# A vision tower on one core: GpSimd's norm-shift row waits for VectorE's logits of the next group

## The chip, the cores and the metric

The kernel runs on one core of a Trainium2 chip. TensorE does the matmuls, VectorE, ScalarE and GpSimd the elementwise work, and SP issues most of the loads and stores; each engine has its own instruction stream, and the streams meet only through semaphores. The metric is the device time of one execution in microseconds. Before the change it is 1238.99 us, the median of three runs (1238.18 to 1242.41).

## The reference

The input is 64 images of 224x224 with three channels, cut into 16x16 patches: 64 x 196 tokens, 256 numbers each after the first product. Then come three steps.

```python
h = patches(x) @ W.T + b                       # tokens, 64 x 196 x 256
h = h + ssm(layernorm(h))                      # x_t = A*x_{t-1} + B u_t ; y = C x + D u
h = h + encoder(layernorm(h))
# encoder, with L = 64 images as the attention axis and 4 heads of 64:
y1 = ln(x + mha(x), g1, be1)
y2 = ln(y1 + moe(y1), g2, be2)
# moe: 8 experts, one per token (argmax of softmax(y1 @ wg)), capacity S // 8,
# a dropped token gets 0; expert = two linear layers of 256 -> 1024 -> 256
```

The two layers of an expert have no nonlinearity between them, so the kernel folds them into one 256x256 product per expert.

## The kernel before

It has three stages behind one another. The first turns patches into tokens, scans them and writes two arrays to HBM. The second, where the change is, does the attention, the first norm and the choice of the expert, and scatters each token's row into a bin of its expert in HBM. The third reads the bins in pairs of 128 rows, applies the expert and the second norm, and scatters the result to the output.

The second stage works on 49 groups of 256 tokens (four positions times 64 images). Every engine has a `step(k)`, a list of stages in a fixed order, each for the group that has come so far: TensorE, for instance, turns group k's input, and in the same step projects group k-3. Steps 6 to 47 run in a loop of six per round, the rest is written out. A wait on a count such as `Q["zg"], m.n() + 1` means that the named result of group m is there.

What the change touches is GpSimd's `y1` (line 1090): it adds the shift of the first norm, be1, to the scaled rows zg and writes the first half of the row that is to be scattered. GpSimd's step is, in this order: `centre(k)` (tm and dz, the logits without their scale, lines 1099 and 1103), `send(k-2)` (two copies into the row, lines 1117 and 1118, the slot, line 1122, and two scatter DMAs, line 1128), `rstd(k)` (ve_z and rs_z, the reciprocal deviation, lines 1086 and 1088), `y1(k-1)` (line 1094), and `count(k-1)` (lines 1110 and 1111).

VectorE's step has thirteen stages. Those that matter here, in order: softmax of group k-2 (mx and ss, lines 1169 and 1171), `normalise(k-2)` (es, rinv and en, lines 1177 to 1182), `shift(k-4)` (nm_z = minus mean times rs_z, line 1195), `logits(k-4)` (two instructions, line 1216), `x_lo(k)` (x2l, the low half of the turned input, line 1157), `gates(k-5)`, `gate_sum(k-3)` (b_lg, line 1209), `residual(k-3)` (z, line 1191), `top_logit(k-4)`, `scaled(k-4)` (zg, line 1201) and `expert(k-4)` (the one-hot row, lines 1225 to 1235). The indices are VectorE's own: when VectorE forms the shift of a group, GpSimd has just made that group's rs_z.

ScalarE makes x2h (line 1054) ahead of x2l, and zn (line 1038) behind nm_z. TensorE's step is: turn the attention weights (line 1347), keys, scores (line 1369), weights times values (line 1397), ranks (lines 1379 to 1383), queries, values, turn the next input (line 1297), and project (lines 1336 and 318). Line 318 is a helper for all products of split float32 numbers; keys and queries write the tiles that the profile calls b.

Of the kernel before, what the change touches and what calls it, by code (L numbers as in the profile page):

```python
# [26 lines left out]
NG = S // G  # L27
# [53 lines left out]
def wait(eng, sem, value, most=None):  # L81

    if isinstance(value, int):
        if most is not None:
            value = min(value, most)
        if value <= 0:
            return
    eng.wait_ge(sem, value)


def apart(eng, passed):


    eng.sem_inc(passed, 1)  # L94


def run(eng, step, first, last, lo, hi, u=2):

    for c in range(first, lo):
        step(At(0, c, u))  # L100
    with eng.Fori(0, (hi - lo) // u) as t:
        for c in range(u):
            step(At(t, lo + c, u))
    for c in range(hi, last):
        step(At(0, c, u))


def build(nc, xt, w_tok, b_tok, log_a, w_b, b_b, w_c, b_c, w_d, b_d, log_dt, w_in, b_qk, b_v, w_o, b_o,
# [4 lines left out]
    with ExitStack() as ctx:  # L113
        def sb(name, shape, dt=F32, c=ctx):
            return c.enter_context(nc.sbuf_tensor(name, shape, dt))

        def sem(name):
            return ctx.enter_context(nc.semaphore(name))
# [45 lines left out]
        with ExitStack() as pre:  # L164
# [34 lines left out]
            @blk.sync  # L199
            def _(sp):  # L200
                for i, (off, src, stride) in enumerate(weights):
                    if stride:
                        src_v = src.rearrange("p (t c) -> p t c", t=FT)
                    else:
                        src_v = src
                    sp.dma_start(columns(wf, off, src, stride), src_v).then_inc(w_loaded[i], 16)
                for i in range(2):
                    sp.dma_start(xf[:, i, :], xt[i]).then_inc(x_loaded[i], 16)
# [688 lines left out]
        with ExitStack() as pb_:  # L897
# [18 lines left out]
            tm, dz, logit = (sb("b_" + n, [P, 2, NE], F32, pb_) for n in ("tm", "dz", "logit"))  # L916
# [27 lines left out]
            Q = {s: sem("b_" + s) for s in names}  # L944
# [131 lines left out]
            @blk.gpsimd  # L1076
            def _(pool):
                g = nc.gpsimd
                g.iota(tix_i[:], [[1, TILES]], base=0, channel_multiplier=0).then_inc(tiota, 1)

                def rstd(m):
                    wait(pool, Q["zsq"], m.n() * 2 + 2)
                    wait(pool, Q["zn"], m.n() * 2)
                    wait(pool, Q["logit"], m.n() * 2)
                    apart(pool, passed["pool"])
                    g.tensor_scalar(ve_z[:], sq[:], 1.0 / D, EPS, ALU.mult, ALU.add).then_inc(Q["zve"], 1)
                    wait(pool, Q["zve"], m.n() + 1)
                    g.tensor_tensor(rs_z[:], ve_z[:], mhalf[:], ALU.pow).then_inc(Q["zrs"], 1)

                def y1(m):  # L1090
                    p = m.slot(2)
                    wait(pool, Q["zg"], m.n() + 1)
                    wait(pool, scattered[p], m.turn(2) * 32)
                    g.tensor_tensor(rows[:, p, :, 0:D], zg[:], r_be1.unsqueeze(1).to_broadcast([P, 2, D]),
                                    ALU.add).then_inc(Q["y1"], 1)

                def centre(m):
                    wait(pool, Q["lg"], m.n() + 1)
                    g.tensor_tensor(tm[:], lg[:, :, NE:NE + 1].to_broadcast([P, 2, NE]),
                                    g_sum.unsqueeze(1).to_broadcast([P, 2, NE]), ALU.mult).then_inc(Q["tm"], 1)  # L1100
                    wait(pool, Q["tm"], m.n() + 1)
                    wait(pool, Q["logit"], m.n() * 2)
                    g.tensor_tensor(dz[:], lg[:, :, 0:NE], tm[:], ALU.add).then_inc(Q["dz"], 1)

                def count(m):

                    wait(pool, Q["order_ps"], m.n() + 1)
                    for s in range(2):
                        wait(pool, Q["acc"], m.n() * 2 + s)
                        g.tensor_tensor(oh_acc[:], oh_acc[:], oh[:, s, :], ALU.add).then_inc(Q["acc"], 1)  # L1110
                    g.tensor_copy(oh_all[:, bass.ds(m.n() * 2, 2), :], oh[:]).then_inc(Q["ohcopy"], 1)

                def send(m):
                    p = m.slot(2)
                    wait(pool, r_loaded[p], (m.turn(2) + 1) * 32)
                    apart(pool, passed["pool"])
                    g.tensor_copy(rows[:, p, :, OFF_S], s_tab[:, bass.ds(m.n() * 2, 2)]).then_inc(Q["scopy"], 1)
                    g.tensor_copy(rows[:, p, :, OFF_I].bitcast(I32),
                                  s_int[:, bass.ds(m.n() * 2, 2)]).then_inc(Q["scopy"], 1)
                    wait(pool, Q["slot"], m.n() + 1)  # L1120
                    apart(pool, passed["pool"])
                    g.tensor_copy(slot_i[:, p, :], slot_f).then_inc(Q["slot_i"], 1)  # L1122
                    wait(pool, Q["slot_i"], m.n() + 1)
                    wait(pool, Q["scopy"], m.n() * 2 + 2)
                    wait(pool, Q["gate"], m.n() + 1)
                    apart(pool, passed["pool"])
                    for s in range(2):
                        g.indirect_dma_start(bins, bass.IndirectOffsetOnAxis(ap=slot_i[:, p, s:s + 1], axis=0),  # L1128
                                             rows[:, p, s, :], None).then_inc(scattered[p], 16)

                def step(k):
                    for m, stage in ((k, centre), (k.back(2), send), (k, rstd),
                                     (k.back(1), y1), (k.back(1), count)):
                        if m.valid(NG):
                            stage(m)

                run(pool, step, 0, NG + 2, 6, 48, FOLD)
# [593 lines left out]
```

## Time and profile before

| | before |
|---|---|
| median of 3 runs, us | 1238.99 |
| profiled execution, span, us | 1244.9 |
| TensorE matmul, busy us (share) | 1098.2 (88%) |
| TensorE weight load | 1030.7 (83%) |
| VectorE | 1047.0 (84%) |
| ScalarE | 723.4 (58%) |
| GpSimd | 782.7 (63%) |

The profiler took one execution, and the span is its time from the first to the last instruction; the page names no other time for it. The busy shares are means over three stages with different limits. The second stage lies between about 550 and 1030 us of the span. Matmuls overlap in the array, so the busy time of a matmul says little about a gap; the idle time ahead of a weight load does. The row of an instruction gives its start, its duration, engine, line, output and inputs, and in brackets how long the engine sat idle before it and what released it. An instruction that was held inside the engine shows as a long one and not as idle time.

### The profile page before, as it was taken

What the parts mean: (1) busy time and instruction counts of PE and PEld (TensorE: products, weight loads), DVE (VectorE), ACT (ScalarE), POOL (GpSimd) and SP (SyncE); (2) the same over time, 40 slices, a digit from 0 to 9 for tenths busy, and PEclk for the clock granted to TensorE, in tenths of its full rate; (3) what the DMA queues carried; (4) which work ended last, traced back from release to release, by engine and by line L of the source; (5) the groups of instructions that cost most, each with busy time, mean ns of one, the idle gap of its engine ahead of it and who ended that gap; (6) DMA issues with size and microseconds to landing.
All of it is one profiled execution on the core that took longest, in us unless ns stands there. A gap on an engine that the chain in (4) does not pass through costs nothing. (4 is left out here: it accounts for less than half of the span.)

```text
span 1244.9 us, 35881 instructions
## 1 busy us (share of the span) xinstructions
PE 1098.2 (88%) x11008; PEld 1030.7 (83%) x11009; DVE 1047.0 (84%) x2829; ACT 723.4 (58%) x1616; POOL 782.7 (63%) x1055
## 2 busy tenths in 40 slices
PE   1899999999999999879899999999999957877873
PEld 0899999999999999868899999999999855666662
DVE  5397888888899999845789999999999957999997
ACT  3355556565656566526577777777777722444442
POOL 1366767666667677411466767676767660787777
PEclk9999999999999999979999999999999978999997
DMA  7444636363555555241433333333333327777772
GB/s 206 141 145 128 207 116 214 109 220 107 170 150 161 161 162 145 79 128 75 138 121 115 122 118 119 115 121 118 119 118 118 103 102 215 212 227 221 227 222 75
DMA packets 97646, 182.79 MB, mean 147 GB/s; under 512 B 12351, under 2 KB 62785, under 8 KB 96258
## 3 DMA queue, kind: packets, MB, share of 16 engines
q1 hardware_dynamic: 82820, 141.02, 38.1%
q0 software_dynamic: 13312, 39.75, 8.7%
q10 hardware_dynamic: 1440, 1.07, 0.3%
q8 instruction: 42, 0.69, 0.2%
q14 instruction: 32, 0.26, 0.1%
HBM read 115.04 MB, written 67.80 MB: 147 GB/s over the span
## 5 line engine op out<-in xcount | busy, mean ns | idle before, releaser
L559 POOL TENSOR_TENSOR xl<-xf,xh 128x512 fp32r<-128x512 f32 x141 | 189.4, 1371 | 171.3 <-ACT xh L472 171.3
L318 PE MATMUL ps_h<-wh,xh 128*128 128x256 f32 x588 | 166.1, 283 | 4.9 <-DVE xl L707 4.9
L318 PE MATMUL ps_h<-wh,xl 128*128 128x256 f32 x588 | 166.5, 283 | 0.0
L318 PE MATMUL ps_h<-wl,xh 128*128 128x256 f32 x588 | 166.1, 283 | 0.0
L1538 POOL DMA_INDIRECT out<-res,c_idx x106 | 123.0, 1160 | 53.0 <-issue 38.0
L1672 PE MATMUL c_ps_y<-w,yt 128*128 x424 | 114.0, 397 | 40.0 <-ACT c_py L1502 36.0
L1128 POOL DMA_INDIRECT bins<-rows,slot_i x98 | 100.3, 1023 | 58.4 <-POOL slot_i L1122 43.5
L318 PE MATMUL b<-x2h,wh 128*128 128x256 f32 x392 | 120.2, 307 | 12.0 <-DVE x2l L1157 10.6
L1672 PEld LDWEIGHTS c_ps_y<-w,yt 128*128 128x128 f32 x424 | 74.0, 193 | 57.5 <-issue 49.9
L318 PEld LDWEIGHTS ps_h<-wh,xh 128*128 128x128 f32 x588 | 112.8, 192 | 5.7 <-DVE xl L707 5.7
L318 PEld LDWEIGHTS ps_h<-wl,xh 128*128 128x128 f32 x588 | 111.7, 190 | 0.0
L318 PE MATMUL b<-x2h,wl 128*128 128x256 f32 x392 | 111.5, 285 | 0.1
L318 PEld LDWEIGHTS ps_h<-wh,xl 128*128 128x128 f32 x588 | 111.6, 190 | 0.0
L318 PE MATMUL b<-x2l,wh 128*128 128x256 f32 x392 | 111.5, 284 | 0.0
L604 DVE TENSOR_TENSOR_SCAN xs<-decay,xs,bu 128x256 f32<-128x256 f32 x96 | 82.2, 898 | 13.6 <-ACT bu L484 7.0
L318 PEld LDWEIGHTS b<-x2h,wh 128*128 128x128 f32 x392 | 74.6, 190 | 22.3 <-issue 16.9
L575 POOL TENSOR_TENSOR h1b<-h1o,rows_c 128x512 f32<-128x512 f32 x49 | 74.1, 1513 | 10.1 <-DVE h1o L651 10.1
L567 POOL TENSOR_TENSOR hb<-h,rows_c 128x512 f32<-128x512 f32 x49 | 71.5, 1459 | 10.0 <-DVE h1o L651 10.0
L508 ACT ACTIVATE nrm_x<-mv_xa,c_eps 128x2 f32<-128x2 f32 x49 | 14.5, 296 | 107.6 <-DVE mv_xa L664 107.6
L1038 ACT ACTIVATE zn<-z,nm_z,rs_z 128x256 f32<-128x256 f32 x98 | 53.5, 593 | 40.5 <-DVE nm_z L1195 40.4
L472 ACT ACTIVATE xh<-xf 128x1536 fp32r<-128x1536 f32 x49 | 72.3, 1477 | 7.4 <-DMA xf<-xt 4.3
L318 PEld LDWEIGHTS b<-x2h,wl 128*128 128x128 f32 x392 | 75.1, 192 | 0.3 <-issue 0.3
(286 smaller groups left out, 4107.0 us busy)
## 6 DMA issues: line engine op xcount, KB each, us to landing
xf<-xt SPq DMA_DIRECT2D x49, 768.0 KB, 5.1
row<-bins SPq DMA_DIRECT2D x106, 257.5 KB
h_dram<-h1b SPq DMA_DIRECT2D x49, 256.0 KB, 5.2
x_dram<-x2o SPq DMA_DIRECT2D x49, 256.0 KB, 5.4
x<-x_dram SPq DMA_DIRECT2D x98, 128.0 KB
rows<-h_dram SPq DMA_DIRECT2D x98, 128.0 KB
w1s<-w1t SPq DMA_DIRECT2D x6, 1024.0 KB, 7.2
w2s<-w SPq DMA_DIRECT2D x8, 516.0 KB, 6.3
```

The costliest lines, as they stand in the source:

```text
L318: last = nc.tensor.matmul(out_ps, a, b, start=(first and i == 0), stop=(i == len(terms) - 1))
L472: nc.scalar.activation(xh[:, p, :], xf[:, p, :], ACT.Copy).then_inc(x_hi, 1)
L508: nc.scalar.activation(nrm_x[:, 0, :], mv_x[:, :, 1], ACT.Sqrt, bias=c_eps[:]).then_inc(x_sd, 1)
L559: last = nc.gpsimd.tensor_tensor(xl[:, p, part], xf[:, p, part], xh[:, p, part].bitcast(F32), ALU.subtract)
L567: nc.gpsimd.tensor_tensor(hb[:, m.slot(3)], h[:, p], r_bcd.unsqueeze(1).to_broadcast([P, 2, D]), ALU.add).then_inc(hb_done, 1)
L575: nc.gpsimd.tensor_tensor(h1b[:, p], h1o[:, p], r_be2.unsqueeze(1).to_broadcast([P, 2, D]), ALU.add).then_inc(h1b_done, 1)
L604: v.tensor_tensor_scan(xs[:, p, t, :], decay[:, t, bass.ds(m.n() * G % N, G)], bu[:, p, t, :], 0.0 if first else xs[:, 1 - p, t, G - 1:G], ...
L1038: A(zn[:, s, :], z[:, s, :], ACT.Identity, bias=nm_z[:, s:s + 1], scale=rs_z[:, s:s + 1]).then_inc(Q["zn"], 1)
L1128: g.indirect_dma_start(bins, bass.IndirectOffsetOnAxis(ap=slot_i[:, p, s:s + 1], axis=0), rows[:, p, s, :], None).then_inc(scattered[p], 16)
L1538: g.indirect_dma_start(out, bass.IndirectOffsetOnAxis(ap=idx[:, b, i:i + 1], axis=0), res[:, b, i, :], None, bounds_check=S - 1, oob_is_er ...
L1672: mm(ps_y[p][:, i, :], yt[:, p, i, t * P:(t + 1) * P], w12[:, bass.ds(e, 1), t * D:(t + 1) * D].rearrange("p a d -> p (a d)"), start=(t == ...
```

## The change

One wait is added ahead of the addition in `y1`. In step k GpSimd waits until VectorE has finished both logits of group k before it adds the row of group k-1. The count is capped for the last group, which has no successor.

```diff
 def y1(m):
     p = m.slot(2)
     wait(pool, Q["zg"], m.n() + 1)
+    wait(pool, Q["logit"], m.n() * 2 + 4, 2 * NG)
     wait(pool, scattered[p], m.turn(2) * 32)
     g.tensor_tensor(rows[:, p, :, 0:D], zg[:], r_be1.unsqueeze(1).to_broadcast([P, 2, D]),
                     ALU.add).then_inc(Q["y1"], 1)
```

## Rows read from the trace of the kernel before

**Rows 1.** Busy us (x instructions) by engine in one stretch; clock, DMA share, GB/s.
```profile
820.00:880.00 60.00, 58.34 (x856) 54.80 (x859) 56.09 (x155) 45.70 (x117) 41.84 (x90) 1.00 0.36 118
```

**Rows 2.** Waits, 636 to 984 us: engine, line, releaser; total us, times, longest.
```profile
PEld b L318 <- issue: 16.9, 38, 0.5
```

**Rows 3.** Timeline of TensorE's weight loads, 803 to 807 us: start, us, instruction.
```profile
803.02 0.47 PEld L1297 LDWEIGHTS ps_o<-ident,x 128*128 128x128 f32 x4
803.46 0.19 PEld L1336 LDWEIGHTS ps_z<-bo_s,two_rows 128*128 128x128 f32 x1
...
805.17 0.47 PEld L1347 LDWEIGHTS b<-ident,en 128*128 128x128 f32 x4
806.18 0.19 PEld L318 LDWEIGHTS b<-x2h,wh 128*128 128x128 f32 x1 [0.54 <-issue]
```

**Rows 4.** Timeline of VectorE, 803 to 813 us.
```profile
803.23 0.69 DVE L1182 TENSOR_TENSOR en<-eb,rinv 128x512 f32<-128x512 f32 x1
803.90 1.26 DVE L1195 TENSOR_TENSOR nm_z<-b_lg,rs_z 128x2 f32<-128x2 f32 x1
805.08 0.38 DVE L1216 SCALAR_TENSOR_TENSOR b_logit<-b_dz,rs_z,gate_sums 128x8 f32<-128x8 f32 x2
805.38 0.68 DVE L1157 TENSOR_TENSOR x2l<-ps_o,x2h 128x512 fp32r<-128x512 f32 x1
...
806.44 0.18 DVE L1209 TENSOR_TENSOR b_lg<-ps_z,xg 128x20 f32<-128x20 f32 x1
...
807.26 0.68 DVE L1201 TENSOR_TENSOR zg<-zn,rows_c 128x512 f32<-128x512 f32 x1
...
811.96 0.69 DVE L1182 TENSOR_TENSOR en<-eb,rinv 128x512 f32<-128x512 f32 x1
```

**Rows 5.** Timeline of GpSimd, 803 to 813 us.
```profile
803.14 0.72 POOL L1088 TENSOR_TENSOR rs_z<-ve_z,mhalf 128x2 f32<-128x2 f32 x1
803.85 1.28 POOL L1094 TENSOR_TENSOR rows<-zg,rows_c 128x512 f32<-128x512 f32 x1
...
805.52 0.19 POOL L1111 COPY oh_all<-oh 128x16 bf16 x1
806.70 0.22 POOL L1099 TENSOR_TENSOR b_tm<-b_lg,gate_sums 128x16 f32<-128x16 f32 x1 [0.99 <-DVE b_lg L1209]
...
807.28 0.70 POOL L1117 COPY rows<-s_tab 128x2 f32 x1
...
809.16 1.08 POOL L1128 DMA_INDIRECT bins<-rows,slot_i  x1 [0.94 <-POOL slot_i L1122]
...
811.86 0.72 POOL L1088 TENSOR_TENSOR rs_z<-ve_z,mhalf 128x2 f32<-128x2 f32 x1
```

**Rows 6.** Timeline of ScalarE, 803 to 813 us.
```profile
803.77 0.60 ACT L1054 ACTIVATE x2h<-ps_o 128x512 fp32r<-128x512 f32 x1 [0.38 <-PE ps_o L1297]
```

**Rows 7.** Timeline of VectorE, 821 to 824 us.
```profile
821.44 1.72 DVE L1182 TENSOR_TENSOR en<-eb,rinv 128x512 f32<-128x512 f32 x1
823.08 0.15 DVE L1195 TENSOR_TENSOR nm_z<-b_lg,rs_z 128x2 f32<-128x2 f32 x1
823.16 0.36 DVE L1216 SCALAR_TENSOR_TENSOR b_logit<-b_dz,rs_z,gate_sums 128x8 f32<-128x8 f32 x2
```

**Rows 8.** VectorE's groups by line and shape, 640 to 930 us: busy us, mean ns.
```profile
L1195 DVE TENSOR_TENSOR nm_z<-b_lg,rs_z 128x2 f32<-128x2 f32 x33 | 34.9, 1056 | 0.0
```

**Rows 9.** Timeline of VectorE, 929 to 931 us, twelve groups behind rows 7.
```profile
929.82 0.15 DVE L1195 TENSOR_TENSOR nm_z<-b_lg,rs_z 128x2 f32<-128x2 f32 x1
```

**Rows 10.** VectorE's groups in the first stage, 100 to 500 us.
```profile
L612 DVE TENSOR_TENSOR sl<-xs,sh 128x512 fp32r<-128x512 f32 x40 | 58.6, 1464 | 0.0
...
L596 DVE TENSOR_TENSOR ul<-ps_t,uh 128x512 fp32r<-128x512 f32 x40 | 27.5, 687 | 1.5
```

**Rows 11.** Timeline of GpSimd, 992 to 995 us.
```profile
992.41 0.22 POOL L1099 TENSOR_TENSOR b_tm<-b_lg,gate_sums 128x16 f32<-128x16 f32 x1 [0.32 <-DVE b_lg L1209]
...
994.36 1.07 POOL L1128 DMA_INDIRECT bins<-rows,slot_i  x1 [0.86 <-POOL slot_i L1122]
```

## The prediction, made before the result was known

> **What bounds the kernel now.** I read the stretches first, then the waits of the stage that the change touches, then the timeline of one group on each engine. The reader should see in the first that in the attention stage no engine idles much: in 60 us TensorE has 58.34 us of matmul and VectorE 56.09 us, GpSimd 41.84 us, at full granted clock [rows 1]. So this stage is paced by two engines that hand work to each other, and the question is which one waits. TensorE's weight loads give the answer: the key matmuls (L318 into b) sit idle ahead of their first load 38 times between 636 and 984 us, 16.9 us in all [rows 2], 0.44 us a group. In one group they stand 1.01 us behind the first transpose of the weights (805.17 to 806.18) [rows 3]; the other set of four transposes, of x2, is followed by the next load after 0.44 us (803.02 to 803.46) [rows 3]. The keys wait for x2l, VectorE's low half of the turned input, which ends at 805.38 + 0.68 = 806.06 [rows 4], 0.12 us ahead of that load.
>
> Why is x2l late? Its other input, ScalarE's x2h, was finished at 803.77 + 0.60 = 804.37 [rows 6]. VectorE was busy for 1.26 us with nm_z, a product of 128x2 numbers, from 803.90 [rows 4]. In another group the same instruction takes 0.15 us [rows 7]. The timeline of GpSimd shows the reason: its add into the rows (line 1094) runs from 803.85 for 1.28 us [rows 5], and nm_z ends with it. Where that add begins ahead of en, en takes 1.72 us instead of 0.69 and nm_z 0.15 [rows 7, 4]. The mean of nm_z over 33 groups, 1056 ns [rows 8], fits 27 groups at 1.26 and six at 0.15, and the six are those in which en pays. So each group loses about 1.1 us of VectorE while GpSimd adds its row. The period of a group is (929.82 - 823.08) / 12 = 8.895 us [rows 7, 9].
>
> **The change part by part.** One wait is added ahead of the add: GpSimd may begin it only once both logits of the following group are there. Nothing is removed and no arithmetic changes; what moves is the start of the add.
>
> VectorE, gain. nm_z falls from 1.26 to 0.15 us, or en from 1.72 to 0.69: 1.03 to 1.11 us less work in line a group. The add then begins behind the logits and lies beside x2l. What that costs x2l is not in this stage's rows, so I bound it: nothing, or the whole 1.1 us back. In the first stage, where GpSimd works on 128x512 subtractions most of the time, a VectorE subtraction with one operand in PSUM takes 687 ns (ul) and one with both operands in SBUF 1464 ns (sl) [rows 10]. x2l reads PSUM and SBUF, like ul, and I take nothing. The Trainium skill (SBUF — State Buffer, Who interferes with whom) says that a VectorE instruction with at most one SBUF input outside the two-port modes does not contend with GpSimd; that is the same answer for x2l, but the same section says that one with two SBUF inputs does contend with a GpSimd instruction that reads SBUF, and that issue order decides who blocks. By that rule zg, a product of two SBUF tiles, can hold GpSimd's moved instructions, which speaks against the change; the trace agrees in that the copy into the row takes 0.70 us beside zg [rows 4, 5].
>
> TensorE, gain. x2l can begin at 804.37 + 0.07 = 804.44 if the logits are through. nm_z at 803.90 and, from its start to the end of the logits, 0.44 us (823.08 to 823.16 + 0.36) [rows 7] give 804.34, so ScalarE's x2h becomes the later of the two, and x2l ends at 805.12 instead of 806.06. TensorE could then load the first keys at 805.17 + 0.44 = 805.61 instead of 806.18: 0.57 us earlier here, 0.44 us on the mean. The 1.1 us of VectorE are thus worth at most 0.44 us; the rest becomes VectorE waiting for TensorE. TensorE's floor for a group is 8.895 - 0.44 = 8.45 us.
>
> GpSimd, loss. Behind the waiting add stand, in its order, the two additions of the counts, the copy of the one-hot rows, tm and dz of the next group, two copies into the row, the slots, two scatter DMAs, ve_z and rs_z. Waiting for them are VectorE's zg (the add has read its input), the expert's one-hot (the copy), the next gate sum and logits (dz), TensorE's ranks (the counts), SP's next row load and the next add (the scatters), and VectorE's nm_z, ScalarE's zn and x2l behind nm_z (rs_z). Step by step from rs_z's end at 803.14 + 0.72 = 803.86: logits through at 804.34, plus 0.08 us for the hand-over (b_lg ends 806.44 + 0.18 = 806.62, tm begins 806.70), gives the add at 804.42 instead of 803.85, 0.57 us later [rows 4, 5, 7]. The one-hot copy then ends at 806.28 instead of 805.71, and tm can begin at about 806.33, where it now begins at 806.70 after 0.99 us of idle time for b_lg [rows 5]. So the delay is covered by idle time with 0.37 us to spare, as b_lg moves earlier with VectorE. The ring rs_z to rs_z, now 811.86 - 803.14 = 8.72 us in this group, could turn in 8.72 - 0.37 = 8.35 us. This holds as long as the first copy into the row is held by zg once, as now: it takes 0.70 us at 807.28 and ends 0.04 us behind zg (807.26 + 0.68 = 807.94) [rows 4, 5]. Without such a hold, tm to the first DMA takes 1.95 us (992.41 to 994.36) [rows 11] instead of 2.46 (806.70 to 809.16), and the ring is 7.84 us. Now zg begins 1.80 us behind the end of the logits (805.08 + 0.38 = 805.46), which would be 806.14: it falls on the one-hot copy and tm instead of the copy into the row. Costing it a whole zg of 0.68 us, the ring is 7.84 + 0.68 = 8.52. The price of the added wait itself has no row; 0 to 0.1 us. The ring thus lies between 7.84 and 8.62 from this cause.
>
> The sum. The slowest of the rings sets the period: VectorE's 8.895 - 1.1 = 7.8, TensorE's 8.45, GpSimd's 7.84 to 8.62. I take 8.52, GpSimd's with a whole zg and nothing for the wait, because zg's hold is a row of this trace and has only moved to its neighbours. That is 8.895 - 8.52 = 0.375 us a group. I count it for the 38 groups in which TensorE was seen waiting, 14.3 us, and nothing for the eleven of the fill and the drain, where x2l is not what TensorE waits for; the last real use of the wait, in the drain, can cost 0.5 us once. The profile's own execution has a span of 1244.9 us and the page gives no time around it; the median of the runs is 5.9 us below that, so 0.5% of the span is this execution's own. A difference of 14.3 us is carried over as it is: 1239.0 - 14.3 = 1224.7.
>
> **The rivals.** First, TensorE alone sets the pace: GpSimd's ring stays below 8.45 because zg's hold overlaps what GpSimd needs anyway. For it speaks the 0.37 us of slack found above. Then the whole 16.9 us come back, and with the six en stalls gone a little more: 1219 to 1222.
>
> Second, GpSimd's ring takes most of it. rs_z (811.86 - 0.37 = 811.49) and en (811.96 - 0.57 = 811.39) change places: today rs_z begins about 0.1 us ahead of en (803.14 against 803.23; 811.86 against 811.96) [rows 4, 5], and en then runs its normal 0.69. If en comes first and holds rs_z in part, the ring is 8.6 to 8.8 us and the gain 4 to 11 us: 1228 to 1235. Against it: the copy that zg held ended only 0.04 us behind zg, so a hold need not add its full length.
>
> Third, no change: the add holds x2l or an instruction beside it for the 1.1 us that nm_z loses. The row of ul speaks against it. 1236 to 1242. The change also does nothing if the logits were through when the add begins today; rows 4 and 5 exclude that, with the logits 1.2 us behind the add's start.
>
> Fourth, slower: en holds rs_z fully. en ends at 811.39 + 0.69 = 812.08, rs_z needs its 0.72 behind that, 812.80, and the ring is 812.80 - 803.86 = 8.94; with 0.1 us for the wait 9.04. It decides from a ring of 8.895 on, and would cost 38 x 0.145 = 5.5 us: 1241 to 1246. For it speaks only that the two starts come so close; against it that a ring this long lets x2l and so en of the following group come still earlier against rs_z, until en is out of the way.
>
> **How the numbers follow.** Forecast (ring about 8.52, 1220 to 1228): 0.45. TensorE alone: 0.17. GpSimd takes most: 0.14. No change: 0.12. Slower: 0.12. A measurement here can tell 0.3%, 3.7 us, from nothing. Faster by more than that (under 1235.3) are the forecast and the two cases that gain, 0.76. Within it lie the no-change case and the lowest end of the slower one, 0.13. Slower beyond it is the rest, 0.11. The predicted time is 1224.7 us; the forecast's own range is 1220 to 1228. The range that should hold 8 in 10 goes from 1216, somewhat under TensorE's 1219 since the hidden gain of the fill has no row, to 1240; it leaves out the slower case and the upper end of no change.
>
> **What would show it.** In the profile after, nm_z has a mean near 0.15 us and no en exceeds 0.8 us (VectorE's step); line 1094 begins behind the logits and x2l stays at 0.68 us beside it (no new hold); the key loads' idle time falls from 16.9 us to a few (TensorE's step); tm's wait for b_lg falls from about 1 us to near nothing, and one of the one-hot copy, tm or dz shows about 0.7 us from zg (GpSimd's step). If nm_z now waits for rs_z, GpSimd is the bound, as forecast; if VectorE waits for TensorE instead, the first rival holds. The prediction is wrong if x2l or esum takes over 1 us, if rs_z lengthens towards 1.3 us beside en, or if the period stays near 8.9.

## The result

The changed kernel takes 1222.79 us (median of four runs, 1219.75 to 1223.17) against 1240.26 us for the kernel before in the runs beside it (1238.18 to 1242.41): a ratio of 0.9846, interval 0.9825 to 0.9866. It is faster by 16.6 to 21.7 us: 17.5 by the two medians, 19.1 by the ratio. In a second set of five rounds it was 1223.78 against 1242.21, ratio 0.9842 (0.9822 to 0.9862). The predicted time was 1224.7 us, the range 1216 to 1240.

The profile of the changed kernel has a span of 1217.6 us; line numbers below the added wait are higher by one. The page's busy times of the engines over the whole span (us, share, instructions):

```profile
PE 1085.5 (89%) x11008; PEld 1029.7 (85%) x11009; DVE 1005.1 (83%) x2829; ACT 720.0 (59%) x1616; POOL 772.5 (63%) x1055
```

The same by stretch, for the 60 us that [rows 1] showed for the kernel before (PE, PEld, DVE, ACT and POOL busy, then the granted clock, DMA share and GB/s):

```profile
820.00:880.00 60.00, 60.00 (x962) 58.32 (x961) 53.01 (x168) 47.19 (x125) 42.35 (x95) 1.00 0.39 127
```

VectorE is 41.9 us less busy in the whole run with the same 2829 instructions, and in the stretch TensorE's matmuls show no gap: 60.00 of 60, and its weight loads take 58.32 us instead of 54.80. The clock is the same, 1.00. Where VectorE's time went is in its groups by line and shape, 640 to 900 us (busy us, mean ns, idle before), which answer to [rows 8]:

```profile
L1183 DVE TENSOR_TENSOR en<-eb,rinv 128x512 f32<-128x512 f32 x32 | 22.1, 692 | 1.1
L1158 DVE TENSOR_TENSOR x2l<-ps_o,x2h 128x512 fp32r<-128x512 f32 x31 | 21.4, 691 | 7.1 <-ACT x2h L1054 7.1
L1210 DVE TENSOR_TENSOR b_lg<-ps_z,xg 128x20 f32<-128x20 f32 x31 | 5.5, 179 | 6.4 <-PE ps_z L318 5.9
L1196 DVE TENSOR_TENSOR nm_z<-b_lg,rs_z 128x2 f32<-128x2 f32 x32 | 5.0, 157 | 0.0
```

nm_z has a mean of 157 ns instead of 1056, en of 692. The new idle time is VectorE's, and it is behind others: 7.1 us for ScalarE's x2h and 5.9 us for TensorE's projection. In the waits from 636 to 960 us the row that stood in [rows 2], TensorE's key loads, is gone. Of the waits that are new, GpSimd's add has the largest:

```profile
POOL rows L1095 <- DVE b_logit L1217: 29.6, 39, 1.3
...
DVE x2l L1158 <- ACT x2h L1054: 9.1, 33, 0.3
DVE b_lg L1210 <- PE ps_z L318: 7.2, 33, 0.3
```

The timeline of one group on GpSimd, 780 to 798 us, answers to [rows 5]:

```profile
782.19 0.72 POOL L1088 TENSOR_TENSOR rs_z<-ve_z,mhalf 128x2 f32<-128x2 f32 x1
783.68 1.30 POOL L1095 TENSOR_TENSOR rows<-zg,rows_c 128x512 f32<-128x512 f32 x1 [0.77 <-DVE b_logit L1217]
...
786.20 0.60 POOL L1104 TENSOR_TENSOR b_dz<-b_lg,b_tm 128x16 f32<-128x16 f32 x1 [0.17 <-POOL b_tm L1100]
786.75 0.18 POOL L1118 COPY rows<-s_tab 128x2 f32 x1
```

And VectorE and TensorE's weight loads in the same group answer to [rows 4] and [rows 3]:

```profile
783.17 0.15 DVE L1196 TENSOR_TENSOR nm_z<-b_lg,rs_z 128x2 f32<-128x2 f32 x1
783.24 0.36 DVE L1217 SCALAR_TENSOR_TENSOR b_logit<-b_dz,rs_z,gate_sums 128x8 f32<-128x8 f32 x2
783.91 0.69 DVE L1158 TENSOR_TENSOR x2l<-ps_o,x2h 128x512 fp32r<-128x512 f32 x1 [0.31 <-ACT x2h L1054]
...
786.04 0.68 DVE L1202 TENSOR_TENSOR zg<-zn,rows_c 128x512 f32<-128x512 f32 x1
```

```profile
784.68 0.47 PEld L1348 LDWEIGHTS b<-ident,en 128*128 128x128 f32 x4
785.12 0.19 PEld L318 LDWEIGHTS b<-x2h,wh 128*128 128x128 f32 x1
```

The add begins behind the logits (783.24 + 0.36 = 783.60) and x2l runs inside it at its normal 0.69 us. The keys' first load follows the transposes after 0.44 us instead of 1.01. In this group zg now holds dz, 0.60 us instead of 0.22, and the copy behind it is free, 0.18 instead of 0.70. Over the groups from 640 to 900 us zg falls on dz in about half of them and on the copy in the others:

```profile
L1104 POOL TENSOR_TENSOR b_dz<-b_lg,b_tm 128x16 f32<-128x16 f32 x31 | 12.6, 406 | 5.0 <-POOL b_tm L1100 5.0
...
L1118 POOL COPY rows<-s_tab 128x2 f32 x31 | 11.4, 369 | 0.5
```

Against 0.22 and 0.18 us that is 0.19 and 0.19, or 0.38 us of hold a group. The period of a group, from nm_z at the same place of two rounds of the loop:

```profile
816.53 0.15 DVE L1196 TENSOR_TENSOR nm_z<-b_lg,rs_z 128x2 f32<-128x2 f32 x1
...
866.59 0.16 DVE L1196 TENSOR_TENSOR nm_z<-b_lg,rs_z 128x2 f32<-128x2 f32 x1
```

(866.59 - 816.53) / 6 = 8.34 us, against 8.895 before. Over the 37 steps between the seventh and the 44th nm_z the stage is 20.3 us shorter (328.9 against 308.5). The two spans differ by 27.3 us, more than the times do. Most of the excess lies in the profiled execution of the kernel before: its last three steps of nm_z took 29.4 us, where the same kernel with two matmuls less in a group (the run with the cut, below) took 23.0 and the changed kernel 24.5. The rest is that the profiled execution of the changed kernel is the fastest of its four, 1219.75 us. Neither part is the change's.

### The profile page after: what moved, and what is told of

It reads as the page before. It is cut to its first block and busy times, and to the rows that moved or that the text cites. A ratio compares the mean times of both kernels' runs of the same rounds, so it can differ in the third digit from the quotient of the medians.

```text
span 1217.6 us, 35925 instructions
## 1 busy us (share of the span) xinstructions
PE 1085.5 (89%) x11008; PEld 1029.7 (85%) x11009; DVE 1005.1 (83%) x2829; ACT 720.0 (59%) x1616; POOL 772.5 (63%) x1055
## 5 line engine op out<-in xcount | busy, mean ns | idle before, releaser
L1095 POOL TENSOR_TENSOR rows<-zg,rows_c 128x512 f32<-128x512 f32 x49 | 63.3, 1292 | 39.7 <-DVE b_logit L1217 36.4
L318 PEld LDWEIGHTS b<-x2l,wh 128*128 128x128 f32 x392 | 74.7, 191 | 0.0
```

The costliest lines, as they stand in the source:

```text
L318: last = nc.tensor.matmul(out_ps, a, b, start=(first and i == 0), stop=(i == len(terms) - 1))
```

## The experiments

Three questions were open: whether the gain is the hold on VectorE and nothing else, which ring paces each kernel, and how close the next one stands. A ring is a chain of work and waits that leads from an instruction of one group to the same instruction of the next; the slowest ring sets the period. A steady measure beside the time is the stretch from the seventh to the 44th nm_z, 37 steps, as above.

**Is it the hold?** First the add was cut to two of 256 columns in the kernel before, without the added wait.

```diff
-g.tensor_tensor(rows[:, p, :, 0:D], zg[:], r_be1..., ALU.add)
+g.tensor_tensor(rows[:, p, :, 0:2], zg[:, :, 0:2], r_be1[:, 0:2]..., ALU.add)
...
+link(v.memset(rows[:, :, :, 0:D], 0.0))
```

The added line runs once, ahead of the stage, and leaves the rest of each row's first half at zero.

> The kernel before, without the added wait; GpSimd's add is cut to 2 of 256 columns of each row (the rest of the first half of a row is left at zero, so the output is not the reference's). Theory H: nm_z stays near 0.15 to 0.3 us, the gain of the change comes back without its wait, and as TensorE then paces alone (8.34 us a group in the changed kernel's trace), the time is 1218 to 1224 us. Rival G (GpSimd's ring paces the changed kernel, as was forecast): with 1.1 us taken out of that ring the time falls clearly below the changed kernel's, 1205 to 1216 us. Rival W (the gain came from the wait itself, by a better order of the engines, not from the hold): about 1238 us.

Measured: 1219.37 us, ratio 0.983 (0.9801 to 0.986); nm_z has a mean of 154 ns, the add 356 ns. The whole gain is there without the wait, so the wait's order isn't what gains; and with 0.94 us less in GpSimd's ring the time is only 3 us under the changed kernel's, with intervals that overlap, and the 37 steps take the same 308.5 us. GpSimd's ring doesn't pace the changed kernel.

Then the wait was loosened, to nm_z only.

```diff
-wait(pool, Q["logit"], m.n() * 2 + 4, 2 * NG)
+wait(pool, Q["znm"], m.n() + 2, NG)
```

> The changed kernel, but GpSimd's add waits for nm_z of the next group only, not for its two logits. Theory H (a VectorE instruction with two SBUF inputs that comes while GpSimd's add runs is held until the add ends): the add can start about 0.1 us behind nm_z's end, and in the changed kernel the logits run 0.07 to 0.43 us behind nm_z's start, so the second logit is at risk. If it starts ahead of the add nothing is held and the time is 1219 to 1225 us, as the changed kernel; if it is held, that logit takes about 1.3 us, the period returns to 8.7 to 8.9 us and the time is 1234 to 1241 us. Rival R (the gain came from nm_z alone, logits can't be held): 1219 to 1225 us and no logit above 0.3 us although the add begins before its end.

Measured: 1221.02 us, ratio 0.9838 (0.9819 to 0.9858). Nothing is held: the logits have a mean of 222 ns. The add does begin before the logits' end here, in 32 of 38 groups, but 0.04 to 0.09 us behind the start of the second one. In this group it began at 787.07, and the two logits end at 786.85 + 0.36 = 787.21:

```profile
786.85 0.36 DVE L1217 SCALAR_TENSOR_TENSOR b_logit<-b_dz,rs_z,gate_sums 128x8 f32<-128x8 f32 x2
```

```profile
787.07 1.30 POOL L1095 TENSOR_TENSOR rows<-zg,rows_c 128x512 f32<-128x512 f32 x1 [0.55 <-issue]
```

That a logit which had begun isn't held fits both theories, so they weren't told apart here. The next run told them.

It left the wait out and put GpSimd's counts ahead of the add, which starts it later by order alone.

```diff
-(k.back(1), y1), (k.back(1), count)
+(k.back(1), count), (k.back(1), y1)
```

> The kernel before, without the added wait, but with GpSimd's counts and one-hot copy (0.6 us) ahead of the add, so that the add starts about 0.65 us behind rs_z's end by order alone; nm_z and the logits need 0.5 us from there. Theory H (only where the add starts matters): nm_z 0.15 us, no instruction held, the whole gain without a wait, 1218 to 1224 us. Rival W (the wait itself is needed to keep the engines in step): held instructions come back in a part of the groups, 1226 to 1240 us.

Measured: 1228.0 us, ratio 0.9881 (0.9858 to 0.9904): three quarters of the gain. The time lies in rival W's range, and held instructions are back in a part of the groups, as it said; theory H's forecast that nothing would be held missed. Five groups of a round show no held instruction. In the sixth, where the loop begins its next round, VectorE comes 0.6 us later against GpSimd, and the add starts too early. VectorE and GpSimd there:

```profile
764.55 0.16 DVE L1195 TENSOR_TENSOR nm_z<-b_lg,rs_z 128x2 f32<-128x2 f32 x1
764.63 1.49 DVE L1216 SCALAR_TENSOR_TENSOR b_logit<-b_dz,rs_z,gate_sums 128x8 f32<-128x8 f32 x2
766.04 0.68 DVE L1157 TENSOR_TENSOR x2l<-ps_o,x2h 128x512 fp32r<-128x512 f32 x1
```

```profile
763.11 0.72 POOL L1088 TENSOR_TENSOR rs_z<-ve_z,mhalf 128x2 f32<-128x2 f32 x1
...
764.80 1.29 POOL L1094 TENSOR_TENSOR rows<-zg,rows_c 128x512 f32<-128x512 f32 x1
```

The logits take 1.49 us instead of 0.36 and end with the add. So a logit is held like nm_z if the add catches it, which settles the question that the run before had left open, and a round takes 0.8 us more than the changed kernel's. What gains is where the add starts; the order gives that start in five of six groups and the wait in all six.

**What paces the kernel before?** Two bias matmuls of the projection, 2 x 0.12 us of TensorE in a group, were left out.

```diff
-mm(b_z[:, s, 0:D + NC], two_rows[:], bo_s[:], start=True, stop=False)
...
-                for t in range(FT)], first=False)
+                for t in range(FT)])
```

The projection's bias is then missing from the output.

> The kernel before, without the same two bias matmuls of TensorE in a group (output not the reference's). Theory V (the kernel before is paced by VectorE's held instruction, and TensorE waits for x2l): TensorE waits longer, nothing is gained, 1237 to 1242 us, with the key loads' idle time up by about 0.24 us a group. Rival P (TensorE paces the kernel before, as its 97% busy share suggests): 12 us less, 1226 to 1231 us.

Measured: 1240.23 us against 1239.69, ratio 1.0004 (0.9992 to 1.0015). Nothing, although TensorE was 97% busy. The saved time shows as waiting, over 34 groups between 636 and 940 us:

```profile
PEld b L318 <- issue: 21.3, 34, 0.8
```

That is 0.63 us a group where [rows 2] had 0.44. VectorE, with its held instruction, paced the kernel before.

**What paces the changed kernel?** The same cut was made there, and then the counts were put ahead of the waiting add, with and without the cut.

> The changed kernel without the two bias matmuls (line 1337) in each group's projection, 2 x 0.12 us of TensorE in a group (the projection's bias is left out, so the output is not the reference's). Theory T with a near tie: TensorE's 8.34 us falls to 8.10, but GpSimd's ring closes in about 8.26, so only 0.08 us a group is gained, 4 us: 1216 to 1220 us. Rival T2 (TensorE alone, GpSimd has slack): 0.24 x 49 = 12 us, 1208 to 1212 us. Rival G (GpSimd already paces): nothing, 1221 to 1225 us.

> The changed kernel with GpSimd's two counts and the one-hot copy placed ahead of the waiting add, so that they fill its wait and leave 0.58 us less in GpSimd's ring. Theory T (TensorE paces the changed kernel): no gain, 1220 to 1225 us, period 8.34. Rival G (GpSimd's ring paces it): the period falls by up to 0.2 us, 1213 to 1219 us.

> The same cut of TensorE's two bias matmuls, and GpSimd's counts ahead of its waiting add, which takes 0.58 us out of GpSimd's ring (output as in the run with the cut alone, not the reference's). Theory T with a near tie: now nothing stands close behind TensorE and the whole 0.24 us a group is gained, 1208 to 1213 us, clearly below the cut alone. Rival T2: the same 1208 to 1212 with and without the counts moved. Rival V (VectorE or ScalarE is next): 1215 to 1221 us in both.

| kernel | us | ratio to before | interval | 37 steps, us |
|---|---|---|---|---|
| changed | 1222.79 | 0.9846 | 0.9825 to 0.9866 | 308.5 |
| changed, cut | 1220.6 | 0.983 | 0.9806 to 0.9855 | 306.8 |
| counts first | 1220.04 | 0.9825 | 0.9803 to 0.9847 | 308.5 |
| counts first, cut | 1210.99 | 0.9765 | 0.9746 to 0.9783 | 301.0 |

The rows do not all come from one chip, so the ratios, each to the kernel before beside it, compare better than the times. Neither edit alone moves the time clearly, and the cut alone shortens a step by 0.05 us; both together give 10 us by the ratios and 11.8 by the times, and 0.20 us a step, so the cut is worth 0.2 us a group and not the 0.24 that was forecast. Theory T2, which had 1208 to 1212 us for the cut alone, is out; the cut alone falls between theory T's 1216 to 1220 and rival G's 1221 to 1225, and the two edits together bear T out. Two rings stand within 0.1 us of each other, and shortening either one alone meets the other. In the cut kernel GpSimd paces: nm_z waits for rs_z in 12 groups, six groups take 49.73 us, 8.29 each, and in two of the six en starts ahead of rs_z, by 0.04 us in one and by 0.82 in the next. VectorE and GpSimd in the first of the two:

```profile
794.67 0.69 DVE L1183 TENSOR_TENSOR en<-eb,rinv 128x512 f32<-128x512 f32 x1
795.99 0.16 DVE L1196 TENSOR_TENSOR nm_z<-b_lg,rs_z 128x2 f32<-128x2 f32 x1 [0.62 <-POOL rs_z L1088]
```

```profile
794.71 1.24 POOL L1088 TENSOR_TENSOR rs_z<-ve_z,mhalf 128x2 f32<-128x2 f32 x1
```

rs_z takes 1.24 us instead of 0.72, behind an en that began 0.04 us before it, and that group takes 8.86 us. In the next group en ends before rs_z begins, and it is ve_z that takes longer, 0.37 us instead of 0.19. The two groups behind the one shown take 8.54 and 8.45, the other three of the round 7.87 to 8.03.

**How thin is the margin?** Two small copies of 128x2 numbers, 0.25 us, were added to GpSimd in each group of the changed kernel, behind the one-hot copy; then the same with the counts, and so the copies, ahead of the add.

```diff
 g.tensor_copy(oh_all[...], oh[:]).then_inc(Q["ohcopy"], 1)
+for i in range(2):
+    g.tensor_copy(pad[:, 2 * i:2 * i + 2], s_tab[:, 0:2])
```

> The changed kernel with two more small copies of 128x2 numbers on GpSimd in each group, about 0.25 us, behind its one-hot copy. From the changed kernel's trace GpSimd's ring closes in about 8.26 us against TensorE's 8.34. Theory T with a near tie: the ring becomes 8.5 us, the period grows by 0.1 to 0.17 us, the time is 1226 to 1231 us. Rival T2 (GpSimd has ample slack, 0.3 us or more): 1221 to 1225 us. Rival G (GpSimd already paces): plus 0.25 us in each of 40 groups, 1232 to 1235 us.

> The two small copies that cost the changed kernel its whole gain (1240.3 us), with GpSimd's counts, the copy and these two copies ahead of the waiting add. If their price was GpSimd's ring, it is gone, as they now lie in the 0.7 us in which GpSimd waits for the logits: 1219 to 1225 us. Rival H2 (the copies cost by holding VectorE's instructions wherever they stand): 1232 to 1241 us.

Measured: 1240.31 us (ratio 0.9992, 0.9978 to 1.0005) with the copies behind the add, 1220.6 us (0.985, 0.9827 to 0.9874) with them ahead of it. The direction was that of the near tie, the price not: no theory had 1240. In that trace nm_z waits for rs_z, and TensorE waits for x2l again. VectorE's wait from 636 to 960 us, and GpSimd's side of a group:

```profile
DVE nm_z L1199 <- POOL rs_z L1089: 29.1, 34, 1.0
```

```profile
787.17 0.76 POOL L1115 COPY pad<-s_tab 128x2 f32<-128x2 f32 x2
...
792.18 0.39 POOL L1087 TENSOR_SCALAR ve_z<-z_sq 128x2 f32<-128x2 f32 x1
```

zg's hold, 0.38 us on dz in the changed kernel, is 0.5 us here on a copy (0.76 for the two), and en now holds ve_z (0.39 instead of 0.19). In one group of six en holds rs_z as well, 1.27 us instead of 0.72. The period is 8.75 us, 0.41 more than the changed kernel's for 0.25 us of work; the longer holds are the difference as far as the rows show it. No run takes them apart.

**Is the kernel with the counts first better?** Five rounds of each on one chip:

> The changed kernel unchanged, five rounds beside the two kernels with the counts moved. Theory T (TensorE paces it, GpSimd 0.05 to 0.1 us behind): 1220 to 1224 us and within 0.2% of the kernel with the counts first. Rival: its near tie costs it something now and then, and it is 0.2 to 0.4% slower than that kernel.

> The changed kernel with the counts ahead of the add, five rounds, beside the changed kernel on the same chip. Theory T: 1218 to 1223 us, no difference to the changed kernel that can be measured, since TensorE paces both. Rival: 3 to 5 us less than the changed kernel.

1223.78 us (ratio 0.9842, 0.9822 to 0.9862) against 1221.76 us (0.9823, 0.98 to 0.9845). It was 2 to 3 us lower both times, and the intervals overlap both times; a gain isn't shown, and over the 37 steps there is none (308.9 against 308.5 us). What is shown is that it takes 0.25 us more work on GpSimd without a clear loss (0.985 against 0.9825, overlapping), which the changed kernel doesn't.

## Why the prediction was right, and where it missed

*The hold.* nm_z was predicted to fall to near 0.15 us and no en to exceed 0.8: 157 and 692 ns. x2l beside the add: 0.69 us, so it isn't held, as the row of ul had said. The Trainium skill (SBUF — State Buffer, Who interferes with whom) says that a VectorE instruction with at most one SBUF input, outside the two-port modes, does not contend with GpSimd; this trace agrees for x2l, 0.69 us beside the add. It also says that one with two SBUF inputs contends with a GpSimd instruction that reads SBUF; the traces agree for nm_z, en and, in the run by order alone, the logits (1.26, 1.72 and 1.49 us). That issue order decides who blocks, which the prediction took from there, the rows do not bear out for the short rs_z: it began 0.09 us ahead of en, and en ran its normal 0.69 us [rows 4, 5].

*TensorE's share.* That the 1.1 us of VectorE are worth only TensorE's wait was right, and 0.44 us was a little too small. From the start of the weights' transposes to the keys' first load a group fell from 0.91 us on the mean to 0.44, which is 0.47; another 0.07 us went from ahead of the transposes, the ranks and the values. The measured period is 8.34 us, not 8.45.

*The ring that paces: the step that failed.* The forecast took GpSimd's ring as the slowest, 8.52 us, with a whole zg of 0.68 us in it. It named the sign for the other case, VectorE waiting for TensorE instead of nm_z for rs_z, and that sign came: nm_z shows no idle time, and b_lg waits for the projection. The first rival, TensorE alone, is what happened, though the time lies 0.8 us above its 1219 to 1222 and inside the forecast's own 1220 to 1228. The mis-sized term is zg's hold: 0.38 us on the mean and not 0.68. The forecast let zg begin 1.80 us behind the end of the logits, on the one-hot copy and tm. It began 2.44 us behind it (783.60 to 786.04), as VectorE now waits 0.31 us for x2h and 0.18 for the projection. That is 0.16 us ahead of dz (786.20): GpSimd was between tm and dz, and only the rest of zg fell on dz, while the copy behind it no longer pays 0.52. So the sign that one of the one-hot copy, tm or dz would show about 0.7 us did not come either: dz has a mean of 0.41, and half of the groups still pay at the copy. The gain is 0.555 us a group and not 0.375. That the time came out within 2 us of the forecast is in part luck. The gain was forecast at 14.3 us and is 17.5 to 19; the stage alone gained 20.3 us in 37 steps, where the forecast's 0.375 make 13.9. Of these 20.3 us 1 to 3 do not reach the whole time, and no run shows where, and the kernel before was 1.3 us slower beside the result than when the forecast was made.

*How far GpSimd stood.* The ring was mis-sized by 0.2 us, but its nearness was real. The cut of TensorE gave nothing clear until GpSimd's counts were moved, and 0.25 us more on GpSimd cost the whole gain.

*The second and fourth rivals.* en ahead of rs_z does not occur in the changed kernel's steady state, which shows 0.15 us for every nm_z. Its price was near, as far as other kernels show it: rs_z grows by 0.52 us in the changed kernel with the cut, and that group took 8.86 us, where 8.94 had been worked out for a full hold without it.

*Third rival.* Nothing took the hold over: no VectorE instruction became longer by more than 15 ns on the mean.

## What to carry to other kernels

A tiny instruction that takes 1.26 us in most groups of a trace and 0.15 in others is held, not working: look for the other engine's instruction that ends with it, and start that one behind the short ones that it would hold. A wait pins this start in every round of a loop, where an order of instructions pins it only while the engines keep step. Before spending an engine's slack, work out the period of each ring separately, and test the next one by adding a quarter of a microsecond to it.

## What the runs showed of the hardware that was not expected

A 0.69 us instruction of VectorE with two SBUF inputs held a short instruction of GpSimd by 0.38 us (dz) to 0.52 us (rs_z, the copy), and which of them pays depends on 0.1 us of phase: rs_z that begins 0.09 us ahead of en runs its 0.72 us and holds nothing [rows 4, 5], rs_z that begins 0.04 us behind en takes 1.24. In the same way the second logit is not held when it begins 0.04 us or more ahead of the add (the run with the loosened wait), and takes 1.34 us when it begins 0.03 us ahead of it (the run by order alone). Two copies of 128x2 numbers cost 0.41 us a group and 17.5 us of the run in one place and nothing clear in another, ahead of the wait and with the counts moved there too.
